# Score-stack rows on every second partition, repeated waits left out, and ScalarE's first table loaded at the start, in a transformer kernel on eight cores

## The chip, the cores and the metric

One Trainium2 chip, all 8 cores, each with the same program. Cores 0 to 3 are one die, 4 to 7 the other. The metric is the device time of the slowest core in microseconds (us); a kernel is launched once. Engines of a core: TensorE (PE; its weight loads are shown apart, as PEld), VectorE (DVE), ScalarE (ACT), GpSimd (POOL) and SyncE (SP). Here SP issues every DMA.

## What is computed

The input is x [2, 1024, 128]. First comes a layer norm, then a stack of four transformer layers beside a LoRA product, and then a second block of causal attention (16 heads of 64) beside a mixture of experts. The stretch that the change touches is the attention of the four layers (16 heads of 8, with a relative-position term):

```python
def _attn(xn, Wq, bq, Wk, bk, Wv, bv, Wo, bo, u):
    q = sh(xn @ Wq.T + bq)
    k = sh(xn @ Wk.T + bk)
    v = sh(xn @ Wv.T + bv)
    scores = jnp.einsum('bhqd,bhkd->bhqk', q, k)
    r = _pos_emb(S)
    rel = jnp.einsum('bhqd,ld->bhql', q + u[None, :, None, :], r)
    scores = (scores + _rel_shift(rel, S, S)) * HEAD_DIM ** (-0.5)
    ...
    p = jax.nn.softmax(scores, axis=-1)
    ctx = jnp.einsum('bhqk,bhkd->bhqd', p, v)
    return ctx @ Wo.T + bo
for l in range(N_LAYER):
    h = h + _attn(_ln(h, ln1_w[l], ln1_b[l]), ...)
    h = h + gelu(_ln(h, ln2_w[l], ln2_b[l]) @ W1[l].T + b1[l]) @ W2[l].T + b2[l]
```

## The kernel before, in words

Four cores compute the whole of one batch entry's four layers (1024 tokens), and in the second block each takes 2 of the 8 blocks of 128 tokens. The four layers go in chunks of 256 tokens (`CW`), 4 per layer, so `k` = 0 to 15 numbers a chunk of a layer; a unit `u` is one chunk with 4 of the 16 heads, so 64 units.

**The stack.** Scores are made by bf16 matmuls over 96 rows. Queries, keys and positions are each split into three bf16 parts (steps S1, S1R, S2, S2R), and the products of parts that matter are stacked along the partitions: `qst` holds the queries' rows, `kst` those of the keys and of the positions, and row r of one meets row r of the other. The parts are written to HBM (`scr`, step SW) and read back (step SR) in three groups a = 0, 1, 2, as each part is ready: group 0 loads 16 rows of `qst` and 8 of `kst`, group 1 32 and 16, group 2 48 and 24. A row is 16 heads x 256 tokens x 2 bytes = 8192 bytes, so a chunk's stack is 144 rows or 1.18 MB. The position rows of `kst` (50 rows, 0.41 MB per chunk) are loaded by step POSR for layers 0 and 1 alone. Two rows more, 96 and 97, carry the maximum of each query.

**The steps.** A is a scores product of which only the maximum is taken (PE L1022, L1026, with the mask at L1031; DVE L1371). MS (POOL) and M (PE L1037) turn a unit's maxima into a row, M2 copies it (DVE L1387) and SP loads it into `qst` (`qst<-nm`). B makes the scores again, transposed (PE L1050, mask L1056), ACT takes the exponential (L867), PV multiplies with the values (PE L1072) into `ctxb`, E copies it out (ACT L874), T turns it back (PE L1080). L1, Q and KV (PE L965; L994; L1001 and L1003) make the next chunk's queries, keys and values; X, O, L2, F1 and F2 are the rest of a layer. In the second block S, EX, TP, CV, XA and XT are the attention, UP (PE L1272, L1273, L1275) and DN (PE L1283) the experts.

**What sets the order.** `make_plan` lists all steps with estimated durations and dependences, and `in_order` puts them into one order by tables of numbers (`URGENCY`, `HEAD_START`, `STACK_IN` and others). Every engine does its part of each step in that one order. Each engine waits for its own next step: nothing overtakes. A wait is a `wait_ge` ahead of an instruction. The first one is carried by the instruction itself (on PE by its weight load); each further one is an instruction of its own. The first A of unit 0 waits for the stack and positions of chunk 0 (`stack_in0`, `pos_in0_0`), that of unit 4 for those of chunk 1.

Of the kernel before, what the change touches and what calls it, by code (L numbers as in the profile page):

```python
# [27 lines left out]
NT = S // P  # L28
TPC = 2
# [17 lines left out]
GROUPS = [(2, 2, 1, 80), (1, 4, 2, 48), (0, 6, 3, 0)]  # L47
PROWS = [(0, 24, 24), (24, 16, 64), (40, 10, 88)]
# [60 lines left out]
URGENCY = {'A': 1.42, 'B': 1.89, 'PV': 2.79, 'T': 2.87, 'E': 0.46, 'M': 4.1, 'M2': 1.07, 'S': 0.56, 'EX': 2.51, 'TP': 2.42, 'CV': 2.67, 'XA': 2.91, 'XT': 2.64, 'UP': 2.24, 'DN': 0.39, 'ROUTE': 1.58, 'WT': 1.97, 'Y': 0.82}  # L109
FIRST = 0.461  # L110
FIRST_STEPS = ("N1", "L1", "Q", "KV", "S1T", "S1", "S1R", "S2", "S2R", "SW", "SR")
HEAD_START = {'T': 0.49, 'X': 0.47, 'O': 0.08, 'N2': 0.71, 'L2': 0.37, 'F1': 0.57, 'F2': 0.17, 'N1': 0.42, 'L1': 1.16, 'KV': 0.09, 'M': 0.18, 'E': 0.49, 'S': -0.36, 'EX': 0.21, 'CV': -0.06, 'XA': 0.31, 'XT': -0.3, 'UP': 0.11, 'DN': -0.19, 'ROUTE': -0.85, 'WT': 0.05, 'Y': -0.85}
# [3 lines left out]
STACK_IN = 5.0  # L116
# [285 lines left out]
def build(nc, x_d, wall_d, vc_d, vb_d, wt_d, fb_d, ld_d, da_d, lu_d, ua_d, rot_d, pos_d,  # L402
# [3 lines left out]
    with ExitStack() as ctx:  # L406
# [108 lines left out]

        def bank_of(step):
            return bank[PLACE[step][0]]

        def take_bank(pe, step):

            b, use = PLACE[step]
            if use:
                pe.wait_ge(s(f"bank_free{b}"), use)
            return bank[b]

        def filled(eng, step):

            eng.wait_ge(s("bank_full"), ITEM[step] + 1)

        def emptied(eng, step):  # L530

            b, use = PLACE[step]
            eng.wait_ge(s(f"bank_free{b}"), use + 1)

        def all_emptied(eng, steps):
# [5 lines left out]
            for b, use in last.items():  # L541
                eng.wait_ge(s(f"bank_free{b}"), use + 1)
# [13 lines left out]
        def weights(eng, l):  # L556

            eng.wait_ge(s(f"weights_in{l}"), 48)

        def dense_weights(eng, l):  # L560

            eng.wait_ge(s(f"dense_in{l}"), 16)
# [14 lines left out]
        def split_rest(eng, step):  # L577
# [7 lines left out]
            if kind == "S1R":  # L585
                eng.wait_ge(s("part1"), SPLIT1[("S1", k)] + 1)
                eng.tensor_tensor(w3[:, buf], w3[:, buf], parts[:, buf, :, 0], ALU.subtract).then_inc(s(f"rest1_{buf}"), 1)
            if kind == "S2R":
                eng.wait_ge(s("part2"), SPLIT2[("S2", k)] + 1)
                if k >= 2:  # L590
                    eng.wait_ge(s(f"part2_out{buf}"), 32 * (k // 2))
# [7 lines left out]
        def routing(dve, part, route, n_route):  # L599
# [23 lines left out]
            if part == 1:  # L623
                dve.wait_ge(s("route_exp"), 1)
# [26 lines left out]
        def _(sp):  # L651
# [13 lines left out]
            for step in PLAN:  # L665
# [29 lines left out]
                if kind == "SW":  # L695
# [945 lines left out]
```

## Time and profile before

| | us |
|---|---|
| median of 3 runs (877.4 to 880.15) | 879.58 |
| the profiled execution, its own time | 878.48 |
| its span on the slowest core (core 1) | 876.7 |
| spans of the eight cores | 870.5 to 876.7 |
| PE busy | 790.1 (90%) |
| DVE busy | 586.1 (67%) |
| ACT busy | 500.5 (57%) |

A profile is one execution. Its times count from the first instruction of a core. Matmuls are pipelined, so a busy PE isn't PE at its peak. "Idle" with an arrow names what ended the idle time. The gap of 1.8 us between the span and the execution's time lies around the span.

### The profile page before, as it was taken

The numbers are of one execution on the slowest core, as the hardware profiler recorded it, in microseconds if no ns is written. First come the engines' busy times: TensorE is split into PE (matmuls) and PEld (weight loads), VectorE is DVE, ScalarE is ACT, GpSimd is POOL, SyncE is SP. The second block draws the span as 40 slices with busy tenths as digits, with TensorE's granted clock in tenths as the row PEclk, the third lists the DMA queues.
The fourth block names the chain that finished last, engine by engine and source line by source line (L and its number), as shares of the span: only waits on it lengthen the run. The fifth ranks groups of instructions, "written<-read, shape, count | busy, mean of one in ns | idle before, by whom it ended". The sixth has DMA issues, their size and how long they took to land.

```text
span 876.7 us, 19191 instructions; the slowest of 8 cores (870.5 to 876.7 us)
## 1 busy us (share of the span) xinstructions
PE 790.1 (90%) x7450; PEld 511.4 (58%) x7450; DVE 586.1 (67%) x1433; ACT 500.5 (57%) x729; POOL 148.3 (17%) x295
## 2 busy tenths in 40 slices
PE   3558998999999999999998999999999999888898
PEld 2324665556656565565554566666555667555587
DVE  4657777776576777778787877567877534377534
ACT  2103676665657656565666565757656774465553
POOL 3220142213013220121222212102201001000000
PEclk9757999999999999999999999999999999999999
DMA  4973173401211603030115130320400111000011
GB/s 104 190 136 67 30 165 73 83 2 37 47 50 32 133 24 61 2 83 2 50 42 105 43 59 10 76 97 2 83 1 2 41 41 32 25 1 1 1 44 49
DMA packets 35417, 46.64 MB, mean 53 GB/s; under 512 B 6746, under 2 KB 31216, under 8 KB 32368
## 3 DMA queue, kind: packets, MB, share of 16 engines
q1 hardware_dynamic: 35328, 45.42, 23.3%
q8 instruction: 60, 0.98, 0.5%
q14 instruction: 29, 0.24, 0.1%
HBM read 35.56 MB, written 9.57 MB: 51 GB/s over the span
## 4 chain that ended last, share of the span: by engine, by line
PE 61%; DVE 17%; issue 4%; ACT 3%; DMA 1%; SPq 0%; POOL 0%; DVEq 0%; ACTq 0%; POOLq 0%
PE ctxb L1072 12%; PE scores L1050 10%; PE bank L1022 8%; DVE mxb L1371 4%; DVE mxa L1371 4%; PE scores L1101 3%; PE bank L1110 3%; PE scores L1056 2%; PE bank L1031 2%; PE scores L1214 2%; PE bank L1238 2%; PE bank L1154 2%; PE bank L1144 2%; PE bank L1080 1%; PE bank L1223 1%
## 5 line engine op out<-in xcount | busy, mean ns | idle before, releaser
L867 ACT ACTIVATE prob<-scores 128x1024 f32<-128x1024 f32 x320 | 289.0, 938 | 194.2 <-PE scores L1050 108.3
L1371 DVE TENSOR_REDUCE mxa<-bank 128x1 f32<-128x512 f32 (+3 forms) x352 | 208.4, 635 | 74.9 <-PE bank L1031 74.0
L1022 PE MATMUL bank<-kst,qst 96*128 96x512 bf16 (+1 forms) x640 | 194.4, 346 | 17.8 <-DMA kst<-scr 9.0
L1050 PE MATMUL scores<-qst,kst 98*128 98x256 bf16 (+1 forms) x1280 | 188.6, 263 | 5.6 <-DMA qst<-nm 4.6
L1371 DVE TENSOR_REDUCE mxb<-bank 128x1 f32<-128x512 f32 x256 | 164.7, 682 | 27.3 <-PE bank L1022 26.5
L1072 PE MATMUL ctxb<-prob,vst 128*9 128x256 f32 (+1 forms) x2560 | 153.5, 359 | 0.0
L1050 PEld LDWEIGHTS scores<-qst,kst 98*128 98x128 bf16 x1280 | 116.8, 98 | 42.8 <-issue 6.6
L1022 PEld LDWEIGHTS bank<-kst,qst 96*128 96x128 bf16 x640 | 60.7, 98 | 82.1 <-issue 23.5
L1031 PE MATMUL bank<-identb,bmask 128*128 128x128 bf16 x512 | 101.1, 224 | 0.0
L1072 PEld LDWEIGHTS ctxb<-prob,vst 128*9 128x9 f32 x2560 | 55.1, 90 | 68.8 <-issue 28.2
L1056 PE MATMUL scores<-bmask,identb 128*128 128x256 bf16 x256 | 67.5, 276 | 0.0
L777 POOL TENSOR_SCALAR vare<-mv 128x2 f32<-128x2 f32 x40 | 10.1, 253 | 275.8 <-DVE mv L1297 275.7
L1031 PEld LDWEIGHTS bank<-identb,bmask 128*128 128x128 bf16 x512 | 51.4, 100 | 5.4 <-issue 0.3
L1026 PE MATMUL bank<-kst,qst 96*128 96x128 bf16 x256 | 47.7, 225 | 1.7 <-DMA kst<-scr 1.2
L800 POOL TENSOR_SCALAR mxs<-mxa 128x8 bf16<-128x8 f32 x64 | 16.1, 251 | 170.8 <-DVE mxa L1378 121.1
L965 PE MATMUL bank<-ident,xn 128*128 128x128 f32 x72 | 15.9, 304 | 28.1 <-DVE xn L1302 26.3
L1307 DVE TENSOR_TENSOR h<-bank,h 128x256 f32<-128x256 f32 x32 | 13.6, 424 | 35.6 <-PE bank L1110 24.3
L1110 PE MATMUL bank<-wall,hid 128*128 128x128 f32 x256 | 32.2, 279 | 1.9 <-DVE mxb L1371 1.9
L1101 PE MATMUL scores<-x2t,wall 128*128 128x256 f32 x128 | 31.8, 391 | 2.2 <-ACT x2t L826 2.1
L1110 PEld LDWEIGHTS bank<-wall,hid 128*128 128x128 f32 x256 | 29.9, 192 | 5.4 <-issue 3.8
L874 ACT ACTIVATE osb<-ctxb 128x256 f32<-128x256 f32 x64 | 24.5, 383 | 12.6 <-PE ctxb L1072 12.4
L786 POOL TENSOR_TENSOR h<-h,vb 128x256 f32<-128x256 f32 x32 | 23.2, 725 | 46.6 <-DVE xn L1302 26.7
(192 smaller groups left out, 1065.6 us busy)
## 6 DMA issues: line engine op xcount, KB each, us to landing
scr<-parts SPq DMA_DIRECT2D x48, 128.0 KB, 2.0
qst<-scr SPq DMA_DIRECT2D x16, 384.0 KB
qst<-scr SPq DMA_DIRECT2D x16, 256.0 KB
wall<-in_moe SPq DMA_DIRECT2D x14, 224.0 KB, 2.8
scr<-parts SPq DMA_DIRECT2D x48, 64.0 KB, 2.4
kst<-scr SPq DMA_DIRECT2D x16, 192.0 KB
wall<-in_wall SPq DMA_DIRECT2D x4, 576.0 KB, 6.2
qst<-scr SPq DMA_DIRECT2D x16, 128.0 KB
```

Of the source, the lines that this page charges most:

```text
L786: pool.tensor_tensor(h[:, span(k), :], h[:, span(k), :], row, ALU.add).then_inc(s("bias_added"), 1)
L867: act.activation(prob[:, e % PBUF, :, 0:w], scores[n % 2][:, :, 0:w], ACT.Exp, scale=SCALE0).then_inc(s("scores_free"), 1)
L874: act.activation(osb[:, u % 2, :], ctxb[:, 0:CW], ACT.Copy).then_inc(s("context_out"), 1)
L1022: mm = pe.matmul(out[:, 0:whole].rearrange("p (j t) -> p j t", t=CW), queries, kst[0:KDOT, l % 2, k0 // CW:(k0 + whole) // CW, head, :], s ...
L1026: mm = pe.matmul(out[:, whole:w], queries, kst[0:KDOT, l % 2, (k0 + whole) // CW, head, 0:w - whole], start=True, stop=not diagonal)
L1031: mm = pe.matmul(out[:, w - P:w], bmask[:, :], identb[:, :], start=False, stop=True)
L1050: mm = pe.matmul(scores[n % 2][:, r, 0:w], kst[0:KMAX, l % 2, st // TPC, g * GH + r, st % TPC * P:(st % TPC + 1) * P], qst[0:KMAX, c, g * ...
L1056: mm = pe.matmul(scores[n % 2][:, r - 1:r + 1, 0:P], identb[:, :], bmask[:, :].unsqueeze(1).to_broadcast([P, 2, P]), start=False, stop=True)
L1072: mm = pe.matmul(ctxb[32 * r:32 * r + HD0 + 1, CW - w:CW], vst[:, l % 2, st, g * GH + r, :], prob[:, n % PBUF, r, 0:w], start=(st == 0), s ...
L1101: mm = pe.matmul(scores[n % 2][:, m, :], wall[:, k // NC % 2, W1 + m * P:W1 + (m + 1) * P], x2t[:, k % 2, :], start=True, stop=True)
L1110: mm = pe.matmul(b[:, x * P:(x + 1) * P], hid[:, m, x * P:(x + 1) * P], wall[:, k // NC % 2, W2 + m * P:W2 + (m + 1) * P], start=(m == 0), ...
L1371: ins = dve.tensor_reduce(out, bank_of(step)[:, 0:n * w].rearrange("p (h t) -> p h t", h=n), AX_X, ALU.max)
```

## The change

It does four things:

1. The rows of a group lie on every second partition. Group 2 (`qst` 0 to 47, `kst` 0 to 23 before) takes the even rows 0 to 94 (`kst` 0 to 46), group 1 (48 to 79; 48 to 63) the odd rows 1 to 63 (1 to 31), group 0 (80 to 95; 80 to 87) the odd rows 65 to 95 (65 to 79). The position rows fill what is left of `kst`: 24 on 48 to 94, 16 on 33 to 63, 8 on 81 to 95, and the last 2 on 96 and 97 by a load of their own, so a POSR issues 4 loads instead of 3.
2. A helper `fresh` remembers for each engine the highest value of each semaphore that it has waited for, and a wait that asks no more is left out. Besides, the wait of the exponential for `context_done` (its buffer in `prob` is free) is taken out altogether. Waits on PE fall from 2289 to 1634, of which waits that are instructions of their own from 590 to 289; on ACT from 1145 to 697, and from 499 to 79.
3. ACT begins with an exponential of one column of `half`, and its table is loaded before any data is there.
4. Four tables of the planner change: `STACK_IN` (the time a stack load is reckoned with) from 5.0 to 4.0, and some entries of `URGENCY` and `HEAD_START` that the diff shows in part. The order of steps changes throughout.

```diff
-GROUPS = [(2, 2, 1, 80), (1, 4, 2, 48), (0, 6, 3, 0)]
-PROWS = [(0, 24, 24), (24, 16, 64), (40, 10, 88)]
+GROUPS = [(2, 2, 1, 65), (1, 4, 2, 1), (0, 6, 3, 0)]
+PROWS = [(0, 24, 48, 95), (24, 16, 33, 64), (40, 8, 81, 96), (48, 2, 96, 98)]
...
-STACK_IN = 5.0
+STACK_IN = 4.0
...
+        known = {}
+
+        def fresh(eng, name, value):
+
+            old = known.get((id(eng), name), 0)
+            known[id(eng), name] = max(old, value)
+            return value > old
...
         def filled(eng, step):
 
-            eng.wait_ge(s("bank_full"), ITEM[step] + 1)
+            if fresh(eng, "bank_full", ITEM[step] + 1):
+                eng.wait_ge(s("bank_full"), ITEM[step] + 1)
...
-                    for first, n, row in PROWS:
-                        load(kst[row:row + n, u, c].rearrange("p h t -> p (h t)").bitcast(F32),
+                    for first, n, row, end_ in PROWS:
+                        load(kst[row:end_:2 if n > 2 else 1, u, c].rearrange("p h t -> p (h t)").bitcast(F32),
                              pos_d[first:first + n, c], f"pos_in{u}_{c}")
...
-                    load(qst[row:row + queries * HD0, c].rearrange("p h t -> p (h t)"),
+                    load(qst[row:row + 2 * queries * HD0 - 1:2, c].rearrange("p h t -> p (h t)"),
                          rows_of[first * HD0:(first + queries) * HD0], f"stack_in{c}")
-                    load(kst[row:row + keys * HD0, l % 2, c].rearrange("p h t -> p (h t)"),
+                    load(kst[row:row + 2 * keys * HD0 - 1:2, l % 2, c].rearrange("p h t -> p (h t)"),
                          rows_of[6 * HD0:(6 + keys) * HD0], f"stack_in{c}")
...
+            if fresh(act, "half_set", 1):
+                act.wait_ge(s("half_set"), 1)
+            act.activation(zsum[:, 0:1], half[:, 0:1], ACT.Exp).then_inc(s("exp_table"), 1)
...
-                    act.wait_ge(s("scores_full"), n + 1)
+                    if fresh(act, "scores_full", n + 1):
+                        act.wait_ge(s("scores_full"), n + 1)
                     e = EXPS[step]
-                    if e >= PBUF:
-
-                        act.wait_ge(s("context_done"), e - PBUF + 1)
```

On PE, at the first A, with the waits. Before, the turning of chunk 2's normed rows (L965) stands ahead of the first A, and its Q right behind the first group:

```order
L965 MATMUL bank<-ident,xn 128x128 [waits bank_free2,ln_done]
L965 MATMUL bank<-ident,xn 128x128
L1026 MATMUL bank<-kst,qst 128x128 [waits bank_free0,pos_in0_0,stack_in0]
L1031 MATMUL bank<-identb,bmask 128x128
...
L1031 MATMUL bank<-identb,bmask 128x128
L994 MATMUL bank<-xt,wall 128x256 [waits bank_free1,bank_free2,weights_in0]
```

After (L1079 is the A product, L1084 its mask, L1014 the turning, L1045 the Q product):

```order
L1079 MATMUL bank<-kst,qst 128x128 [waits bank_free2,pos_in0_0,stack_in0]
L1084 MATMUL bank<-identb,bmask 128x128
...
L1084 MATMUL bank<-identb,bmask 128x128
L1014 MATMUL bank<-ident,xn 128x128 [waits bank_free1,ln_done]
L1014 MATMUL bank<-ident,xn 128x128
L1045 MATMUL bank<-xt,wall 128x256 [waits bank_free2,bank_free1]
```

Chunk 2's turning now stands behind the first two groups of A, and with it behind the wait for the stack.

On PE near the end, where the experts' first DN (L1283) comes. Before:

```order
L1275 MATMUL scores1<-wtt,wall 128x256
L1223 MATMUL bank0<-ident,prob 128x128 x4
L1283 MATMUL ctxb<-wall,w3 128x128
L1283 MATMUL bank2<-wall,w3 128x128
L1238 MATMUL bank1<-kst,qst 64x128 x8
L1272 MATMUL scores0<-w3,wall 128x256
```

After (L1299 is TP, L1314 CV, L1323 XA, L1354 UP, L1364 DN):

```order
L1354 MATMUL scores1<-wtt,wall 128x256
L1299 MATMUL bank0<-ident,prob 128x128 x4
L1314 MATMUL bank1<-kst,qst 64x128 x8
L1314 MATMUL bank0<-kst,qst 64x128 x16
L1323 MATMUL bank1<-ident,kst 128x128 x2
L1299 MATMUL bank0<-ident,prob 128x128 x4
L1299 MATMUL bank1<-ident,prob 128x128 x4
L1364 MATMUL ctxb<-wall,w3 128x128
```

Two CV, an XA and two TP now stand between the TP and the first DN, which waits for ACT's last exponentials.

## Rows read from the trace of the kernel before

**Rows 1.** The page: PE's busy time, and the granted clock in 40 slices of the span.

```profile
PE 790.1 (90%) x7450; PEld 511.4 (58%) x7450; DVE 586.1 (67%) x1433; ACT 500.5 (57%) x729; POOL 148.3 (17%) x295
PEclk9757999999999999999999999999999999999999
```

**Rows 2.** Stretches of core 1: length, busy time by engine (instructions), clock, DMA share, GB/s.

```profile
0.00:70.00 70.00, 30.23 (x156) 19.12 (x156) 37.97 (x107) 8.96 (x13) 20.07 (x47) 0.77 0.69 138
70.00:757.00 687.00, 657.45 (x6432) 417.78 (x6430) 483.38 (x1137) 427.94 (x577) 128.23 (x248) 1.00 0.22 51
757.00:877.00 120.00, 102.47 (x867) 74.52 (x865) 64.71 (x189) 63.62 (x140) 0.00 (x0) 0.98 0.06 18
```

**Rows 3.** Timeline of core 1, chunk 0: start, length, engine, line, instruction, idle before.

```profile
9.07 1.28 ACT L826 ACT_TABLE_LOAD   x1 [9.07 <-PE bank L965]
...
11.07 2.04 PE L994 MATMUL bank<-xt,wall 128*128 128x256 f32 x4 [1.66 <-ACT xt L826]
```

**Rows 4.** Timeline of core 1: group 2 of chunk 0's stack is issued; the first A.

```profile
25.72 0.42 SPq L653 DMA_DIRECT2D qst<-scr  x1
26.18 0.45 SPq L653 DMA_DIRECT2D kst<-scr  x1
...
33.99 0.29 PE L1026 MATMUL bank<-kst,qst 96*128 96x128 bf16 x1 [1.22 <-DMA kst<-scr]
```

**Rows 5.** Timeline of core 1: chunk 1's stack, first and last load; unit 4's first A.

```profile
38.44 0.32 SPq L653 DMA_DIRECT2D qst<-scr  x1
...
40.64 0.45 SPq L653 DMA_DIRECT2D kst<-scr  x1
...
51.68 0.40 PE L1022 MATMUL bank<-kst,qst 96*128 96x256 bf16 x1 [7.16 <-DMA kst<-scr]
```

**Rows 6.** Stretches of core 1, columns as in rows 2.

```profile
26.00:34.00 8.00, 0.69 (x3) 0.30 (x3) 4.19 (x14) 2.10 (x3) 3.12 (x4) 0.55 1.01 175
39.00:40.00 1.00, 1.00 (x16) 0.97 (x15) 0.96 (x3) 0.00 (x0) 0.05 (x1) 1.00 0.95 339
42.00:51.00 9.00, 2.26 (x22) 1.28 (x20) 3.74 (x7) 0.84 (x1) 2.64 (x2) 0.80 0.92 131
```

**Rows 7.** Timeline of core 1: chunk 2's group 2, chunk 3's positions, the maxima, the first B.

```profile
59.70 0.30 SPq L653 DMA_DIRECT2D qst<-scr  x1
...
60.55 1.33 SPq L653 DMA_DIRECT2D kst<-in_pos  x3
...
62.62 8.71 SPq L653 DMA_DIRECT2D qst<-nm  x12
...
69.38 0.61 PE L1050 MATMUL scores<-qst,kst 98*128 98x256 bf16 x2 [4.64 <-DMA qst<-nm]
```

**Rows 8.** Spans of two cores.

```profile
core 1: 876.7 us, clock 0.977
...
core 7: 870.5 us, clock 0.976
```

**Rows 9.** Timeline of core 7: the same two PE waits as in rows 5 and 7.

```profile
47.68 0.40 PE L1022 MATMUL bank<-kst,qst 96*128 96x256 bf16 x1 [3.75 <-DMA kst<-scr]
64.55 0.61 PE L1050 MATMUL scores<-qst,kst 98*128 98x256 bf16 x2 [3.81 <-DMA qst<-nm]
```

**Rows 10.** Timeline of core 1: the only later wait of PE for a stack.

```profile
460.18 0.45 SPq L653 DMA_DIRECT2D kst<-scr  x1
...
467.97 0.39 PE L1022 MATMUL bank<-kst,qst 96*128 96x512 bf16 x1 [1.84 <-DMA kst<-scr]
```

**Rows 11.** Timeline of core 1: steps that follow each other with their waits long fulfilled.

```profile
440.13 0.22 PE L1031 MATMUL bank<-identb,bmask 128*128 128x128 bf16 x1
...
440.19 0.28 PE L1050 MATMUL scores<-qst,kst 98*128 98x128 bf16 x2
...
447.10 3.60 ACT L867 ACTIVATE prob<-scores 128x1024 f32<-128x1024 f32 x4 [3.27 <-PE scores L1050]
```

**Rows 12.** Timeline of core 1: the first DN.

```profile
838.53 0.46 PE L1283 MATMUL ctxb<-wall,w 128*128 128x128 f32 x2 [1.21 <-ACT hid L936]
```

More of the change, by code:

```diff
@@ L556, in weights @@
         def weights(eng, l):
-            eng.wait_ge(s(f"weights_in{l}"), 48)
+            if fresh(eng, f"weights_in{l}", 48):
+                eng.wait_ge(s(f"weights_in{l}"), 48)
         def dense_weights(eng, l):
-            eng.wait_ge(s(f"dense_in{l}"), 16)
+            if fresh(eng, f"dense_in{l}", 16):
+                eng.wait_ge(s(f"dense_in{l}"), 16)
         def rows(b, n):
@@ L782, in add_row @@
             def add_row(step, k, l, which):
-                pool.wait_ge(s("ln_done"), TPC * (NORMED[step] + 1))
+                if fresh(pool, "ln_done", TPC * (NORMED[step] + 1)):
+                    pool.wait_ge(s("ln_done"), TPC * (NORMED[step] + 1))
                 row = vb[:, l % 2, which:which + 1, :].to_broadcast([P, TPC, D])
@@ L842, in _ @@
                     if step[1] >= 2:
-                        act.wait_ge(s("scores_full"), STEP_B[("F1", step[1] - 2)] + 1)
+                        if fresh(act, "scores_full", STEP_B[("F1", step[1] - 2)] + 1):
+                            act.wait_ge(s("scores_full"), STEP_B[("F1", step[1] - 2)] + 1)
                     affine(step, x2t, step[1], "ln2w", "ln2b")
@@ L927, in _ @@
                         w = EXTENT[slot] * P
-                        act.wait_ge(s("max1_ready"), n + 1)
+                        if fresh(act, "max1_ready", n + 1):
+                            act.wait_ge(s("max1_ready"), n + 1)
                         if j == 1:
                             for a in range(3):
-                                act.wait_ge(s(f"part{a}_out{(NK - 1) % 2}"), 32 * ((NK - 1) // 2 + 1))
+                                if fresh(act, f"part{a}_out{(NK - 1) % 2}", 32 * ((NK - 1) // 2 + 1)):
+                                    act.wait_ge(s(f"part{a}_out{(NK - 1) % 2}"), 32 * ((NK - 1) // 2 + 1))
                         if j >= 2:
@@ L959, in _ @@
         def _(pe):
-            pe.wait_ge(s("ident_set"), 3)
+            if fresh(pe, "ident_set", 3):
+                pe.wait_ge(s("ident_set"), 3)
             def transposes(step, src, k):
@@ L1278, in _ @@
                     j = step[1]
-                    pe.wait_ge(s("hidden"), 2 * (j + 1))
+                    if fresh(pe, "hidden", 2 * (j + 1)):
+                        pe.wait_ge(s("hidden"), 2 * (j + 1))
                     if j == 0:
-                        pe.wait_ge(s("scores1_free"), NU1)
+                        if fresh(pe, "scores1_free", NU1):
+                            pe.wait_ge(s("scores1_free"), NU1)
                     for x in range(SLOTS):
@@ L1299, in ln_apply @@
             def ln_apply(step, k, src, dst):
-                dve.wait_ge(s("ln_rstd"), STATS_OF[step] + 1)
+                if fresh(dve, "ln_rstd", STATS_OF[step] + 1):
+                    dve.wait_ge(s("ln_rstd"), STATS_OF[step] + 1)
                 for t in tiles(k):
@@ L1322, in _ @@
                 if kind == "SX":
-                    dve.wait_ge(s(f"x_in{step[1]}"), 16)
+                    if fresh(dve, f"x_in{step[1]}", 16):
+                        dve.wait_ge(s(f"x_in{step[1]}"), 16)
                     ln_stats(step, step[1], h)
@@ L1326, in _ @@
                     ln_apply(step, step[1], h, h)
-                    dve.wait_ge(s("ln_done"), TPC * (NORMED[step] + 1))
+                    if fresh(dve, "ln_done", TPC * (NORMED[step] + 1)):
+                        dve.wait_ge(s("ln_done"), TPC * (NORMED[step] + 1))
                     ln_stats(step, step[1], h)
@@ L1341, in _ @@
                     if k < NC:
-                        dve.wait_ge(s(f"rot_in{k}"), 16)
+                        if fresh(dve, f"rot_in{k}", 16):
+                            dve.wait_ge(s(f"rot_in{k}"), 16)
                     if k >= 2:
-                        dve.wait_ge(s(f"part3_{k % 2}"), k // 2)
-                    dve.wait_ge(s("bu_ready"), 2 * (l + 1))
+                        if fresh(dve, f"part3_{k % 2}", k // 2):
+                            dve.wait_ge(s(f"part3_{k % 2}"), k // 2)
+                    if fresh(dve, "bu_ready", 2 * (l + 1)):
+                        dve.wait_ge(s("bu_ready"), 2 * (l + 1))
                     filled(dve, step)
@@ L1502, in _ @@
                     j = step[1]
-                    dve.wait_ge(s("silu"), j + 1)
+                    if fresh(dve, "silu", j + 1):
+                        dve.wait_ge(s("silu"), j + 1)
                     if j >= 2:
-                        dve.wait_ge(s("down"), j - 1)
+                        if fresh(dve, "down", j - 1):
+                            dve.wait_ge(s("down"), j - 1)
                     b = score1[j % 2]
```

241 lines of the change are left out of this document (160 added, 81 removed).

## The prediction

> **What bounds the kernel now.** I read the page first, then stretches, then the timeline at each place where PE stands idle. PE is busy 90% of the span [rows 1], but not evenly. The stretches [rows 2] split the 877 us: 0 to 70 has PE busy 30.2 of 70, 70 to 757 has 657.5 of 687, 757 to 877 has 102.5 of 120. So 39.8 us of idle PE lie in the first 70, and 29.5 in the next 687. Work taken off an engine helps little in the middle, where PE is the bound; a microsecond by which the first B comes sooner should shift all that follows.
>
> What holds the start is a chain over ScalarE, HBM and the DMA queue. ACT's table load sits in it: PE's transposes are done at 9.07, the load takes 1.28, and PE's Q product starts only at 11.07 [rows 3]. Then PE waits for data three times: for chunk 0's stack, 1.22 before 33.99 [rows 4]; for chunk 1's stack, 7.16 before 51.68 [rows 5]; and for the row of maxima in front of the first B, 4.64 before 69.38 [rows 7], which is 2 KB per load but queued behind chunk 2's group 2 and chunk 3's positions, issued at 59.70 and 60.55.
>
> That these are waits for the speed of transfers, and not for their issue, the DMA columns show [rows 6]. In 39 to 40, when a dense weight load to all 128 partitions goes, the engines are 95% busy and move 339 GB/s, 357 at full share. In 42 to 51, when chunk 1's stack goes, they are 92% busy and move 131, 142 at full share. So a byte of the stack holds an engine 357 / 142 = 2.5 times as long. The 9 us at 131 GB/s are 1.18 MB, which is the stack's 144 rows of 8192 bytes: the stack takes 9.0 us. The difference between both kinds of load that the code shows is where rows lie: 128 partitions, against 48, 32, 24 or 16 neighbours.
>
> **The change, part by part.** All against the profiled execution (span 876.7, own time 878.48; the median is 1.1 above that).
>
> *Table load.* It moves to a time at which ACT has nothing to do; PE's Q waits for ACT alone. Gain 1.28 [rows 3], bounds 0 and 1.28. What is next late is the same chain, since the next steps on DVE, ACT and SP follow one from the other.
>
> The Trainium skill ("ScalarE: Activation LUTs", What ACT_TABLE_LOAD costs) puts a drain of about 1.38 us beside a load of 1.28, 2.66 together, for every switch. Here the load ends at 10.35 and PE's Q, with ACT's copy of xt between, starts at 11.07, so there is no room for such a drain; with it the sum would be 1.4 us larger.
>
> *Spread rows: the rate.* No row shows a load in the new layout. The bounds of its rate are the two above: as now (factor 1), and that of the dense load (2.5). The two loads of group 2 now reach into both halves of the partitions; group 1 stays in the lower half and group 0 in the upper, but each over twice as wide a stretch, and 128 partitions are not reached. I take 1.5, about the middle by ratio.
>
> - Chunk 0: groups 1 and 2, 120 rows or 0.98 MB, are what is late at 33.99. At 131 GB/s they take 7.5 us (the 7.8 from 26.18 to 33.99 agree [rows 4]); at factor 1.5 it is 5.0. The queue also carries other loads then, at a mean of 175 GB/s [rows 6], so I take 2.0 and not 2.5. Bounds 0 and 4.5.
> - Between the two stacks, chunk 1's positions: 0.41 MB, 3.1 us, at 1.5 it is 2.1. Gain 1.0, bounds 0 and 1.9.
> - Chunk 1: 9.0 us become 6.0. Gain 3.0, bounds 0 and 5.4. PE's work on chunk 0 begins 3.3 sooner too, so its wait shrinks from 7.16 by 1.0 + 3.0 to 3.2 and isn't used up.
> - The first B: chunk 2's group 2 (72 rows, 0.59 MB) and chunk 3's positions (0.41 MB), 1.0 MB together, stand before the maxima: 7.6 us at 131 GB/s become 5.1, gain 2.5. M itself comes when A is through, so the two need not move together. I take 2.0, bounds 0 and 4.64.
> - The later stack wait of 1.84 [rows 10]: its loads shrink by more than that, but the order around it is new. I take 1.0, bounds 0 and 1.84.
>
> How much this is by the port map is one sentence of the Trainium skill ("SBUF — State Buffer", Door 1): bits 4 to 2 and bit 6 of a partition's number pick one of 16 ports, and 0 to 63 reach no more of them than 0 to 31. By it the fullest port takes 4 rows and not 8 of the 48-row load, 2 and not 4 of the 16-row ones; an estimate from these counts, load by load, is a factor near 1.55, and the sum would be 0.5 us larger. The engine share in 42 to 51 agrees that something else than the engines' own rate is the limit there.
>
> *Extra loads.* Each POSR issues one more, 0.44 on SP (1.33 for three [rows 7]). The first has SP idle behind it, the third stands before loads that queue anyway. The second delays the write of chunk 1's parts and the fourth the first `qst<-nm`, which comes 0.74 after that POSR's end, 61.88 to 62.62. Cost 0, bounds 0 and 0.9.
>
> *Repeated waits.* On PE, B's first product starts 0.06 after the start of the mask product before it, though it carries a wait [rows 11]; a product of 128 columns takes that long, so a fulfilled wait on the instruction costs nothing. The waits that are instructions of their own lie on PE's queue, which runs ahead of the array. On ACT the four exponentials at 447.10 take 3.60 for a single one's 1.02 [rows 11], so they overlap although each has two waits. I take 0, bounds 0 and 3.
>
> *New order.* L1 and Q of chunk 2 now stand behind the first two groups of A. PE has nothing else before 33.99, so what they lose depends on when the stack lands: at 33.99 they would start 2 us later than now, at 30.7 they start about when they did. At the end, the first DN's wait of 1.21 for ACT's last exponentials [rows 12] gets two TP, two CV and an XA in front: gain 1.0, bounds 0 and 1.2. All else in the middle has PE at 96% in both orders, as far as dependences tell; I take 0, and 3 us either way for the range.
>
> Does a shift at the start reach the end? The cores of this one execution tell. Core 7 starts chunk 1 at 47.68 and its first B at 64.55 [rows 9], 4.83 before core 1 [rows 7]; its span is 6.2 shorter [rows 8]. So it carries through in full.
>
> The clock also hangs on this: 42 to 51 has a granted clock of 0.80 where 39 to 40 has 1.00 [rows 6], and the first five digits on the page dip to 5 [rows 1], one of two levels, 1.2 GHz, behind the idle stretches. A shorter wait can only help; DVE sets that pace, so I count nothing.
>
> The sum: 1.28 + 2.0 + 1.0 + 3.0 + 2.0 + 1.0 + 1.0 = 11.3 us. The first B comes at 69.38 - 9.3 = 60.1. The execution would take 878.48 - 11.3 = 867.2, and a median 1.1 more, 868.3; rounded, **868.0**.
>
> **The rivals.**
>
> *Full rate.* The stack loads reach the dense rate. The sum becomes 1.28 + 4.5 + 1.9 + 5.4, but chunk 0's A work of some 10.5 us (33.99 to 44.5) then limits, so that chunk 1 begins at best 1.28 + 4.5 + 7.16 = 12.9 sooner; with 4 more at the first B and 3 later, 20. Time 860. For it: the dense load's 339 GB/s. Against: the 32-row load stays in one half.
>
> *Given back.* The stacks land sooner, but chunk 2's and 3's own chains (three splits of 1.6 us each on POOL, writes, reads) come next, and half of the 9.3 is lost again as waits at the first B or behind it: 868 + 5 = 873. For it: chunk 2's group 2 was issued only at 59.70, 19 us behind chunk 1's. Against: core 7.
>
> *No faster loads.* All loads share 16 engines, and an engine has as many rows as before, 3 of the 48-row load. If the time per row is one of reading HBM or of the engine, it stays. Then the table's 1.28 and DN's 1.0 are left: 879.6 - 2.3 = 877.3. Against it stands the 2.5 [rows 6], from reads of the same HBM. The Trainium skill argues for this rival: "DMA: Bandwidth & Descriptors", Rules for kernel authors, says of two transfers to disjoint halves not to bother, since they serialize on the same engines.
>
> *Slower.* As the last, and L1 and Q of chunk 2, behind the wait for the stack, start 2 us later. Its parts, its stack, and with them the first B's queue come 2 later, and the new order elsewhere leaves PE 4 us more idle because a step waits in front of ready ones: 877.3 + 2 + 4 = 883. It decides from a stack that lands after 32.1, where L1 ran before.
>
> **How the numbers follow.** Forecast 864 to 871: 0.52. Given back, 871 to 876.5: 0.17. Full rate, 857 to 864: 0.14. No faster loads: 0.10. Slower: 0.07. The range that leaves out no more than 2 in 10 is **861 to 876**: it takes in most of full rate and all of given back. About 0.3% (2.6 us) is what a measurement of this kernel can tell from no change. Faster than 876.9: 0.52 + 0.17 + 0.14, and 0.03 of the third case, 0.86. Within: 0.08. Slower: 0.06.
>
> **What would show it.** In the new profile: no table load at 9, PE's Q at about 9.8; the first A at 30 to 31.5; unit 4's first A at 43 to 46, with a wait under 4; the first B at 58 to 62; the stretch of chunk 1's stack at about 200 GB/s with a share near 0.9. If GB/s over share stays near 142, the loads are no faster. If the first B is 9 sooner but the span isn't, it was given back. PE's groups should keep their means. The prediction is wrong if the middle, 70 to 757, takes over 3 us more or less from the first B on.

## The result and the profile after

| | before | after |
|---|---|---|
| median, us | 878.99 (877.23 to 880.15, 5 executions) | 868.97 (867.67 to 870.08, 6 executions) |
| profiled execution, its own time | 878.48 | 868.02 |
| span of core 1 | 876.7 | 866.2 |
| spans of the eight cores | 870.5 to 876.7 | 860.5 to 866.2 |

Here and below, executions in which the cores of one die ran longer at a lower granted clock are left out (one of the kernel before, at 978.64, here). The ratio is 0.9884, with a 95% interval of 0.9866 to 0.9902: about 10 us faster, where 868.0 had been forecast. The page, in the lines that answer to [rows 1]:

```profile
PE 795.5 (92%) x7450; PEld 518.5 (60%) x7450; DVE 586.7 (68%) x1433; ACT 501.8 (58%) x730; POOL 147.5 (17%) x295
PEclk9969999999999999999999999999999999999999
```

Stretches of core 1, which answer to [rows 2] and, with the last, to the chunk-1 stretch of [rows 6] (length, busy time of PE, PEld, DVE, ACT and POOL, PE's granted clock, DMA share, GB/s):

```profile
0.00:70.00 70.00, 43.17 (x243) 28.86 (x244) 45.46 (x124) 14.16 (x21) 20.80 (x48) 0.88 0.60 148
70.00:757.00 687.00, 655.87 (x6376) 418.28 (x6375) 481.72 (x1134) 428.98 (x580) 126.72 (x247) 0.99 0.18 50
...
37.00:44.60 7.60, 5.29 (x45) 3.67 (x43) 5.80 (x12) 1.69 (x2) 3.27 (x2) 1.00 0.93 192
```

PE's idle time in the first 70 us fell from 39.8 to 26.8. In the middle it did not fall (29.5 and 31.1). While chunk 1's stack lands, and with it rows of chunk 2's positions (7.6 us at 192 GB/s are 1.46 MB, the stack alone is 1.18), the engines are as full as before (0.93 against 0.92) and move 192 GB/s, 206 at full share. Before it was 142: a factor of 1.45 for rows of both kinds, where I took 1.5.

The start of core 1, from its timeline (start, length, engine, line, instruction, idle before), against [rows 3 to 5] and [rows 7]:

```profile
0.73 1.28 ACT L867 ACT_TABLE_LOAD   x1 [0.73 <-PEq L1736]
...
9.75 2.04 PE L1045 MATMUL bank<-xt,wall 128*128 128x256 f32 x4 [0.38 <-ACT xt L861]
...
29.51 0.29 PE L1079 MATMUL bank<-kst,qst 96*128 96x128 bf16 x1 [5.92 <-DMA kst<-scr]
...
44.65 0.28 PE L1075 MATMUL bank<-kst,qst 96*128 96x256 bf16 x1 [2.10 <-DMA kst<-scr]
...
58.33 0.60 PE L1106 MATMUL scores<-qst,kst 98*128 98x256 bf16 x2 [0.95 <-DMA qst<-nm]
```

| core 1 | before | foreseen | after |
|---|---|---|---|
| PE's first Q | 11.07 | 9.8 | 9.75 |
| first A | 33.99 | 30.7 | 29.51 |
| unit 4's first A (wait) | 51.68 (7.16) | 44.4 (3.2) | 44.65 (2.10) |
| first B | 69.38 | 60.1 | 58.33 |
| from the first B to the end of the span | 807.3 | 805.3 | 807.9 |

So on core 1 the start gave more than foreseen, 11.05 instead of 9.28, and what follows gave nothing where I had counted 2.0. Core 1 was the last to reach its first B before, at 69.38 where the mean of the eight cores was 67.1; after, the mean is 58.15. By the means the start gave 9.0, as foreseen, and what follows 1.4. The experiments show that this second amount is made of two opposite ones.

### The profile page after: what moved, and what is told of

Its sections match the earlier page's. It is cut to its first block, busy times and chain, and to the rows that moved or that the text cites. A ratio compares the mean times of both kernels' runs of the same rounds, so it can differ in the third digit from the quotient of the medians.

```text
span 866.2 us, 18358 instructions; the slowest of 8 cores (860.5 to 866.2 us)
## 1 busy us (share of the span) xinstructions
PE 795.5 (92%) x7450; PEld 518.5 (60%) x7450; DVE 586.7 (68%) x1433; ACT 501.8 (58%) x730; POOL 147.5 (17%) x295
## 4 chain that ended last, share of the span: by engine, by line
PE 72%; DVE 15%; ACT 5%; DMA 3%; issue 2%; SPq 2%; POOL 1%; DVEq 0%; POOLq 0%; ACTq 0%
PE ctxb L1132 13%; PE scores L1106 13%; PE bank L1075 11%; PE bank L1173 4%; PE scores L1163 4%; DVE mxa L1460 3%; DVE mxb L1460 3%; PE scores L1112 3%; PE bank L1084 3%; PE bank L1314 2%; PE bank L1141 2%; PE scores L1289 2%; ACT prob L908 2%; PE bank L1045 2%; SPq L672 2%
## 5 line engine op out<-in xcount | busy, mean ns | idle before, releaser
L1460 DVE TENSOR_REDUCE mxa<-bank 128x1 f32<-128x512 f32 (+3 forms) x352 | 208.4, 634 | 59.5 <-PE bank L1084 58.4
L1075 PEld LDWEIGHTS bank<-kst,qst 96*128 96x128 bf16 x640 | 60.1, 99 | 73.6 <-issue 24.9
L1084 PE MATMUL bank<-identb,bmask 128*128 128x128 bf16 x512 | 101.3, 225 | 0.0
L1084 PEld LDWEIGHTS bank<-identb,bmask 128*128 128x128 bf16 x512 | 51.7, 101 | 4.6 <-issue 0.3
L1079 PE MATMUL bank<-kst,qst 96*128 96x128 bf16 x256 | 47.8, 225 | 6.2 <-DMA kst<-scr 5.9
L1173 PE MATMUL bank<-wall,hid 128*128 128x128 f32 x256 | 34.9, 294 | 1.8 <-DVE mxb L1460 0.9
L1173 PEld LDWEIGHTS bank<-wall,hid 128*128 128x128 f32 x256 | 32.9, 207 | 4.6 <-issue 2.7
L1014 PE MATMUL bank<-ident,xn 128*128 128x128 f32 x72 | 16.1, 307 | 19.6 <-DVE xn L1385 19.0
```

The costliest lines, as they stand in the source:

```text
L1075: mm = pe.matmul(out[:, 0:whole].rearrange("p (j t) -> p j t", t=CW), queries, kst[0:KDOT, l % 2, k0 // CW:(k0 + whole) // CW, head, :], s ...
L1079: mm = pe.matmul(out[:, whole:w], queries, kst[0:KDOT, l % 2, (k0 + whole) // CW, head, 0:w - whole], start=True, stop=not diagonal)
L1084: mm = pe.matmul(out[:, w - P:w], bmask[:, :], identb[:, :], start=False, stop=True)
L1173: mm = pe.matmul(b[:, x * P:(x + 1) * P], hid[:, m, x * P:(x + 1) * P], wall[:, k // NC % 2, W2 + m * P:W2 + (m + 1) * P], start=(m == 0), ...
L1460: ins = dve.tensor_reduce(out, bank_of(step)[:, 0:n * w].rearrange("p (h t) -> p h t", h=n), AX_X, ALU.max)
```

## The experiments

Three stretches of each profiled execution are compared below: up to the first B, from there to the last B of layer 3 ("layers"), and the rest ("second block"). They are means over cores 4 to 7, read from each core's timeline. In some of these executions the other four cores had a granted clock of 0.95 to 0.97 from 700 on, where it was mostly 0.98 or 0.99 elsewhere; this is why only four are used. Ratios are those of the whole time to the kernel before on the same chip.

| kernel | rows | table | waits | order | ratio (95%) | to first B | layers | second block |
|---|---|---|---|---|---|---|---|---|
| before | | | | | 1 | 66.6 | 648.9 | 157.1 |
| rows_only | new | | | | 0.9921 (0.9893 to 0.9949) | 59.2 | 648.9 | 158.5 |
| old_all_waits | new | new | | | 0.9886 (0.9864 to 0.9908) | 59.5 | 648.8 | 158.0 |
| old_pe_waits | new | new | PE's | | 0.9881 (0.9852 to 0.9910) | 58.3 | 648.4 | 156.9 |
| no_numbers | new | new | new | | 0.9847 (0.9822 to 0.9872) | 57.9 | 646.4 | 156.4 |
| all_but_numbers (the same kernel) | new | new | new | | 0.9853 (0.9828 to 0.9879) | 58.8 | 645.9 | 156.2 |
| ctx_wait | new | new | all but one | | 0.9855 (0.9833 to 0.9877) | 58.3 | 646.2 | 156.0 |
| after | new | new | new | new | 0.9884 (0.9866 to 0.9902) | 57.8 | 649.1 | 156.2 |
| no_rows | | new | new | new | 0.9992 (0.9978 to 1.0006) | 65.0 | 651.1 | 156.7 |
| numbers_only | | | | new | 1.0052 (1.0033 to 1.0070) | 66.0 | 652.8 | 157.9 |
| old_pos_early | new | new | new | | 0.9830 (0.9804 to 0.9855) | 56.1 | 646.2 | 156.1 |
| pos_ahead (the same kernel) | new | new | new | | 0.9831 (0.9808 to 0.9855) | 56.9 | 647.7 | 157.1 |
| inputs_ahead | new | new | new | | 0.9824 (0.9802 to 0.9847) | 56.1 | 645.7 | 156.1 |

The two pairs of the same kernel show how far one profile can be trusted: they differ by up to 0.9 in the first stretch, 1.5 in the second and 1.0 in the third.

### The rows alone, and all but the rows

```diff
-GROUPS = [(2, 2, 1, 80), (1, 4, 2, 48), (0, 6, 3, 0)]
-PROWS = [(0, 24, 24), (24, 16, 64), (40, 10, 88)]
+GROUPS = [(2, 2, 1, 65), (1, 4, 2, 1), (0, 6, 3, 0)]
+PROWS = [(0, 24, 48, 95), (24, 16, 33, 64), (40, 8, 81, 96), (48, 2, 96, 98)]
```

This and its four lines at the loads, on the kernel before, is rows_only. The same taken out of the changed kernel is no_rows.

> The kernel before with the rows on every second partition and nothing else; steps stand in the old order. Theory (the loads' rate is what the start waits for, and the spread rows raise it about 1.5 times): the first B comes 6 to 8 us sooner than 69.38, unit 4's first A at 45 to 48, the time falls by 7 to 9 us, to 870 to 872. Rival (the gain came with the new order of steps, and the rate matters only together with it): the time stays within 3 us of 879. Rival (SP's longer issues eat the rate): the stack's bytes per share rise to about 200 GB/s, but SP's loads start later and the time falls by less than 5 us.

> The changed kernel with its rows put back on neighbouring partitions (3 position loads per chunk instead of 4). Theory: it loses what the rows gave, 8 to 9 us, so 877 to 878; first A at 32 to 33, unit 4's first A at 50 to 51, first B at 67 to 69. Rival (the rows give less than half, the rest is order, waits and table): 869 to 873.

Measured: rows_only 871.52 against 878.67, no_rows 878.06. Alone the rows are worth 0.8%, some 7 us; on top of the rest they are worth 1.1% (0.9992 against 0.9884), some 9.5 us. Both sit in the start: the first B comes 7.4 and 7.2 us sooner. The rate theory holds, and the rivals fall by which the rows count only together with the new order, lose their gain to SP's longer issues, or give less than half. In no_rows the waits for the stack are back, on core 1:

```profile
30.80 0.29 PE L1079 MATMUL bank<-kst,qst 96*128 96x128 bf16 x1 [8.14 <-DMA kst<-scr]
...
48.21 0.39 PE L1075 MATMUL bank<-kst,qst 96*128 96x256 bf16 x1 [4.71 <-DMA kst<-scr]
...
65.36 0.61 PE L1106 MATMUL scores<-qst,kst 98*128 98x256 bf16 x2 [4.21 <-DMA qst<-nm]
```

These are up to 2 us earlier than the 32 to 33, 50 to 51 and 67 to 69 that I had expected, and no_rows stays at 878 nonetheless: something behind the first B costs what the rest gains ahead of it.

### The new order alone, and all but the new order

```diff
-STACK_IN = 5.0
+STACK_IN = 4.0
```

With the entries of `URGENCY` (CV, XA) and `HEAD_START` (L1, UP, DN, ROUTE, WT), on the kernel before, this is numbers_only: eight numbers in three tables. The changed kernel with the old values is no_numbers: it has the instructions of PE in the order of the kernel before.

> The kernel before with the planner's new numbers alone (STACK_IN, URGENCY, HEAD_START), so in the new order, with contiguous rows, all waits and the late table. Theory: 1 us for the first DN's wait and nothing else, 876 to 880; from the first B to the end about 806, as the kernel before has 807.3. Rival (the new order makes the gain): 872 or less. Rival (chunk 2's turning and Q, now behind the stack that lands at 34, delay the start): first B at 71 to 72, time 880 to 883.

> The changed kernel in the old order of steps (rows, waits and table stay). Theory: 1 us more than the changed kernel, 869 to 871; first B at 59 to 61. Rival (the new order is what lets the faster loads count): 873 or more. Rival (the new order cost what the start gained): 866 or less.

Measured: numbers_only 883.24 against 878.67, no_numbers 865.68. The new order costs 0.5% alone, and 0.4% on top of the rest (0.9884 against 0.9847). That is 3 to 5 us. It was expected to give 1. My theory falls, in both runs, and so do the rivals by which the order makes the gain; the one by which it costs what the start gained has its number. The table says where the cost lies: in the layers, 646.4 against 649.1 (the six kernels in the old order without the repeated waits have 645.7 to 647.7), and not in the start or in the second block. The waits of PE from 58 to the last B, on core 5, in no_numbers (engine, line, waited for: us in all, times, longest):

```profile
PE bank L1014 <- DVE xn L1385: 4.8, 11, 0.9
PE bank L1141 <- ACT osb L916: 3.4, 11, 0.6
...
PE bank L1075 <- DVE nm L1477: 1.6, 3, 0.6
```

and in the changed kernel:

```profile
PE bank L1014 <- DVE xn L1385: 5.4, 12, 1.1
PE bank L1075 <- DVE nm L1477: 5.2, 11, 1.0
...
PE bank L1141 <- ACT osb L916: 1.3, 6, 0.3
```

In the new order an A product comes eleven times instead of three to a bank that still holds the row of an M, which DVE has yet to copy out (`nm`, L1477), and waits 5.2 us for that instead of 1.6. The T products wait 2.1 less. That is the largest new wait, but these rows alone don't sum to 2.7; how the rest is spread was not taken apart, nor which of the eight numbers brings it. So it is shown that the new order costs 3 to 5 us, and in part only by which waits.

The 1 us at the first DN wasn't there either. Core 1 of the changed kernel, against [rows 12]:

```profile
829.24 1.28 ACT L982 ACT_TABLE_LOAD   x1
...
830.53 0.69 ACT L982 ACTIVATE hid<-ctxb,nmax 128x512 f32<-128x512 f32 x1
...
832.12 0.46 PE L1364 MATMUL ctxb<-wall,w 128*128 128x128 f32 x2 [1.62 <-ACT hid L982]
```

DN waits 1.62 where it waited 1.21, although two TP, two CV and an XA now stand ahead of it. ACT's last exponentials stand behind the copies of just those steps (the x1 and x2 of L985 and L991 in its queue) and behind a table load of 1.28, so the steps that were to fill the gap hold up its end too.

### The waits

old_all_waits is no_numbers with every wait back, old_pe_waits leaves repeated ones out on PE alone, ctx_wait puts back only the exponential's own:

```diff
             known[id(eng), name] = max(old, value)
-            return value > old
+            return True
...
                     e = EXPS[step]
+                    if e >= PBUF:
+                        act.wait_ge(s("context_done"), e - PBUF + 1)
```

(old_pe_waits returns `value > old or eng is not nc.tensor`; ctx_wait has the second part alone.)

> Spread rows and early table, all waits as before, old order of steps. It stands between rows_only (871.5) and no_numbers (865.7), which leave 5.8 us for table and waits together. Theory (the waits cost 3 to 5 us, spread thinly over the chains between engines): 869 to 871, and it grows against no_numbers by some 0.3 us per 250 products through the layers and faster in the second block. Rival (the early table gives it nearly all, by a changed start): 866 to 867.

> As no_numbers, but repeated waits are left out on PE alone; ACT, DVE, POOL and SP keep theirs, and the exponential its wait for context_done. Theory (PE's extra wait instructions of 51 ns stand in chains from ACT and DVE to PE): near no_numbers, 865.5 to 867.5. Rival (ACT's waits, above all that of each exponential for context_done, lengthen the chain from scores to PV): near old_all_waits, 869 to 871.

> The same kernel as no_numbers, again, so that the three beside it can be held against it on one chip: ratio to the kernel before 0.982 to 0.987.

> As no_numbers, with the exponential's wait for context_done put back and nothing else. On the four cores whose clock was undisturbed, ACT's, DVE's, POOL's and SP's waits together were worth 2.9 us of span (863.5 against 860.6). Theory (it is this wait, which stands in all of the 320 exponentials, in the chain from scores to PV): 2 to 3 us more than all_but_numbers. Rival (it is the repeated waits of ACT and DVE on f32 chains such as L1014 and L1163): within 1 us.

Measured: 871.48 (0.9886) with all waits, 870.88 (0.9881) without PE's, on one chip, where the kernel before had 882.08. On another chip, all_but_numbers had 0.9853 (0.9828 to 0.9879) and ctx_wait 867.59, 0.9855 (0.9833 to 0.9877). The theory of old_pe_waits (865.5 to 867.5) falls, and so does that of ctx_wait (2 to 3 us). The waits together are worth 0.9886 less 0.9850, about 0.35% or 3 us; by the stretches of cores 4 to 7 it is 1.6 ahead of the first B, 2.4 in the layers and 1.6 in the second block, 5.6 in all. The intervals of the ratios just overlap, and the first and third stretch differ little more than the same kernel does from itself. What shows that it isn't 0 is a part of the layers that repeats from core to core and chip to chip: the second fourth of the B products takes 165.5 in every kernel with all waits and the old order (before, rows_only, old_all_waits) and 164.6 in every one without, the last fourth 150.5 and 150.0.

The exponential's wait for `context_done`, which stood ahead of 316 of the 320 exponentials, costs nothing: ctx_wait has 164.6 and 150.0 too, and its ratio is that of its neighbour. With it ACT has 384 wait instructions of its own, without it 68. What costs is the repeated waits. In the trace PE has 540 such instructions down to 284, ACT 239 to 68 besides the 316 of the exponentials, DVE 209 to 125, POOL 117 to 99 (so the trace holds other numbers than the counts given with the change: the kernel before has 540 on PE and 555 on ACT, the changed one 282 and 69). By whole stretches PE's removal gave 2.8 us of the 5.6 and the others' 2.8. But of PE's only 0.4 lies in the layers; there the others gave 2.0 of 2.4, and in the two fourths that repeat, old_pe_waits has 165.2 and 150.5, which is 0.3 of 1.4 for PE. By the ratios too nearly all of it comes with the others. So in the layers it is mostly the repeated waits of ACT, DVE and POOL that cost; how it divides in the start and in the second block, and among the three, stays open.

### Where a load's rows lie, by itself

probe is the changed kernel, and behind its output SP loads rows of 8192 bytes into `qst`, four loads of a layout and then a wait; then pairs, two loads of all 128 partitions, and two whole stacks in either layout.

```diff
+            for part in PROBES:
+                both(*[(part, c) for c in range(NC)])
+            both(((0, 32, 1), 0), ((64, 96, 1), 0), ((0, 32, 1), 1), ((64, 96, 1), 1))
+            both(((0, 32, 1), 0), ((32, 64, 1), 0), ((0, 32, 1), 1), ((32, 64, 1), 1))
+            both(((0, 128, 1), 0), ((0, 128, 1), 1))
```

> The changed kernel, and behind its output SP loads rows of 8192 bytes from scr into the stack's place in several layouts, four loads each and then a wait, so that each layout's rate is measured by itself; the time as a whole is some 150 us longer and says nothing. Port theory (a load goes as fast as its rows are spread over both halves): 48 rows on even partitions take half the time of 48 neighbours; 16 on odd 65 to 95 half that of 80 to 95; 32 on odd 1 to 63 the same as 48 to 79, and 32 neighbours 0 to 31 the same; two loads of 32 rows on 0 to 31 and 64 to 95 half the time of 0 to 31 and 32 to 63; a whole stack takes a third less in the new layout. Rival (an engine serves each of its rows at its own rate): all times go by the rows alone, and none of these pairs differs. Rival (neighbours themselves collide): 32 rows on 1 to 63 beat 32 on 0 to 31 too.

Stretches of core 1, each from the first packet of a layout to the end of its last (columns as above; the clock is PE's, which has nothing to do there). Two layouts more aren't shown: 32 on 0 to 31, 5.1 us, and 16 on every sixth partition, 2.8. In this order: 48 neighbours (0 to 47), 48 on even 0 to 94, 32 neighbours (48 to 79), 32 on odd 1 to 63, 32 on every third, 16 neighbours (80 to 95), 16 on odd 65 to 95, the pair 0 to 31 with 64 to 95, the pair 0 to 31 with 32 to 63, all 128, two stacks as before, two stacks as after.

```profile
872.90:883.30 10.40, 0.00 (x0) 0.00 (x0) 0.00 (x0) 0.00 (x0) 0.00 (x0) 0.56 0.96 151
885.60:891.70 6.10, 0.00 (x0) 0.00 (x0) 0.00 (x0) 0.00 (x0) 0.00 (x0) 0.50 0.92 255
893.30:898.30 5.00, 0.00 (x0) 0.00 (x0) 0.00 (x0) 0.00 (x0) 0.00 (x0) 0.50 0.93 210
900.40:905.50 5.10, 0.00 (x0) 0.00 (x0) 0.00 (x0) 0.00 (x0) 0.00 (x0) 0.50 0.92 201
914.50:919.40 4.90, 0.00 (x0) 0.00 (x0) 0.00 (x0) 0.00 (x0) 0.00 (x0) 0.50 0.72 209
920.70:924.60 3.90, 0.00 (x0) 0.00 (x0) 0.00 (x0) 0.00 (x0) 0.00 (x0) 0.50 0.95 134
927.30:930.00 2.70, 0.00 (x0) 0.00 (x0) 0.00 (x0) 0.00 (x0) 0.00 (x0) 0.50 0.67 191
936.30:941.20 4.90, 0.00 (x0) 0.00 (x0) 0.00 (x0) 0.00 (x0) 0.00 (x0) 0.50 0.84 214
942.80:947.80 5.00, 0.00 (x0) 0.00 (x0) 0.00 (x0) 0.00 (x0) 0.00 (x0) 0.50 0.93 210
949.60:955.60 6.00, 0.00 (x0) 0.00 (x0) 0.00 (x0) 0.00 (x0) 0.00 (x0) 0.50 0.89 347
957.00:976.30 19.30, 0.00 (x0) 0.00 (x0) 0.00 (x0) 0.00 (x0) 0.00 (x0) 0.50 0.89 123
978.30:990.80 12.50, 0.00 (x0) 0.00 (x0) 0.00 (x0) 0.00 (x0) 0.00 (x0) 0.50 0.83 188
```

Core 5: 32 on every third, where 32 neighbours take 5.0, and the pair 0 to 31 with 64 to 95, where the other pair takes 4.9:

```profile
906.70:910.70 4.00, 0.00 (x0) 0.00 (x0) 0.00 (x0) 0.00 (x0) 0.00 (x0) 0.50 0.90 262
927.90:932.60 4.70, 0.00 (x0) 0.00 (x0) 0.00 (x0) 0.00 (x0) 0.00 (x0) 0.50 0.90 223
```

Two stacks take 12.5 us instead of 19.3 on core 1, a factor of 1.54; on the mean of the eight cores it is 12.1 instead of 18.2, a factor of 1.51. The loads of 48 rows gain, 10.4 to 6.1 us for four, and those of 16 rows, 3.9 to 2.7. The stack's loads of 24 and 8 rows, and its 16 rows of `kst`, were not timed by themselves. For 32 rows neighbours in both halves (48 to 79), odd rows in the lower half and 0 to 31 are alike, 5.1 on the mean; every third row, which core 1 shows at 4.9, takes 4.0 to 4.9 and 4.4 on the mean. The rival by which an engine serves each row at its own rate falls, since 48 rows differ; so does the one by which neighbours collide, since 32 neighbours take no longer than 32 odd rows. The pair in both halves was expected to take half the time and doesn't: 4.9 against 5.0 here, 4.7 against 5.1 on the mean of the cores. So a load gains by how its own rows lie, and hardly by another load going to the other half beside it. Nor is it the two halves as such: the 16 odd rows stay in the upper half and gain, and the 32 neighbours lay in both already.

By the Trainium skill ("SBUF — State Buffer", Door 1) the fullest port of a load takes 8 rows of the 48 neighbours, 4 of the spread 48, 4 of any 32 except every third (3), 4 and 2 of the 16. Added up over the six loads of a stack that is 28 and 18, an estimated factor of 1.56, and the trace agrees with 1.54 on core 1 and 1.51 on the mean. Load by load the trace agrees in the order only: four rows on the fullest port go with 6.1, 5.0 and 3.9 us for 48, 32 and 16 rows. That the pairs are nearly alike agrees with the Trainium skill ("DMA: Bandwidth & Descriptors", Rules for kernel authors), that two transfers to disjoint halves serialize.

The price is on SP. Four issues of 48 rows, in the old layout and in the new:

```profile
872.00 1.72 SPq L793 DMA_DIRECT2D qst<-scr  x4
```

```profile
884.28 2.39 SPq L793 DMA_DIRECT2D qst<-scr  x4
```

### The positions and inputs ahead of time

In the changed kernel SP has become a part of the chain at the start. Core 1:

```profile
24.47 0.75 SPq L672 DMA_DIRECT2D h<-in_x  x1
...
24.88 0.84 ACT L892 ACTIVATE parts<-w 128x768 bf16<-128x768 f32 x1 [4.84 <-DVE w L598]
25.27 2.60 SPq L672 DMA_DIRECT2D kst<-in_pos  x4
...
27.91 0.89 SPq L672 DMA_DIRECT2D scr<-parts  x2
```

Chunk 1's first parts are made at 25.72 and written from 27.91 on, since the positions' four issues take 2.60; three took 1.33 to 1.41 before. Before that, on the other hand, SP and the DMA engines have nothing to do for a while. Stretches of the same core, columns as above:

```profile
10.00:12.00 2.00, 2.00 (x5) 1.57 (x6) 0.06 (x1) 0.00 (x0) 0.60 (x1) 1.00 0.02 8
12.00:14.00 2.00, 1.50 (x6) 1.10 (x4) 1.67 (x5) 0.00 (x0) 0.00 (x0) 1.00 0.00 0
```

Two kernels, both no_numbers otherwise, use that:

```diff
-        step(("POSR", 0, c), .2 + c, [("DGE", 1.1)], [("ROT", c)] + ([stack_asked[c - 1]] if c else []))
+        step(("POSR", 0, c), .2 + c, [("DGE", 1.1)], [("POSR", 0, c - 1)] if c else [("ROT", 0)])
```

is old_pos_early and, again, pos_ahead. inputs_ahead changes SP's queue alone:

```diff
+            early = [("POSR", 0, 0), ("POSR", 0, 1), ("IN", 2), ("ROT", 2), ("POSR", 0, 2), ("IN", 3), ("ROT", 3)]
+            rest = [x for x in PLAN if x not in early]
+            at = rest.index(("ROT", 1)) + 1
-            for step in PLAN:
+            for step in rest[:at] + early + rest[at:]:
```

> As no_numbers, but the positions of chunks 1 to 3 for layer 0 are loaded right behind those of chunk 0, while SP and the DMA engines have nothing to do (10 to 16 us); the order of PE, DVE, ACT and POOL is unchanged. If SP's issues (2.6 us per chunk's positions) and the queue are on the chain of the start, chunk 1's writes are issued 2.5 sooner, its stack lands 2 to 4 sooner, and the time is 862 to 864. Rival (the early loads push back chunk 0's stack): 866 or more.

> The same kernel as old_pos_early, again, beside all_but_numbers. Its undisturbed cores had spans 2.3 us shorter (858.3 against 860.6): 1.5 to 3 us less than all_but_numbers. Rival (what it gains by the first B is given back): within 1 us.

> As no_numbers; in SP's queue alone the positions of chunks 1 and 2 and the input and rotation loads of chunks 2 and 3 stand ahead of chunk 0's writes, while the positions of chunk 3 stay. Chunk 1's parts then find SP free: in old_pos_early chunk 0's last stack load was followed by 1.2 us of such loads. Theory: chunk 1's stack lands about 1 us sooner than there, unit 4's first A at 41 to 42, and the time is within 1 us of pos_ahead, since by then PE and DVE work at chunk 0's A. Rival (the early queue fills and chunk 0's stack lands later): 1 us or more slower than pos_ahead.

Measured, ratios to the kernel before: old_pos_early 866.15, 0.9830 (0.9804 to 0.9855); pos_ahead 865.41, 0.9831 (0.9808 to 0.9855); inputs_ahead 864.43, 0.9824 (0.9802 to 0.9847), beside all_but_numbers with 0.9853. Core 1 of inputs_ahead:

```profile
25.27 4.71 SPq L672 DMA_DIRECT2D scr<-parts  x6
```

```profile
56.04 0.61 PE L1109 MATMUL scores<-qst,kst 98*128 98x256 bf16 x2 [0.41 <-DMA qst<-nm]
```

The writes of chunk 1 follow at once, and the first B of cores 4 to 7 comes at 56.1 on the mean, 1.8 sooner than in no_numbers; the span there is 858.0 against 860.7 and 861.0. But pos_ahead has 861.7: its first B comes 1.0 sooner than in no_numbers, and its layers take 1.3 longer, where the same kernel as old_pos_early had a span of 858.4. All three intervals overlap those of no_numbers and all_but_numbers. So that the first B comes sooner is shown, and that the whole time falls from 0.985 to 0.983 or 0.982 is likely and not shown. (old_pos_early was expected at 862 to 864. It has 866.15, but on a chip where the kernel before has 882.08; by its ratio it would have 863.7 on the chip of no_numbers.) Against the changed kernel, 0.9824 against 0.9884, inputs_ahead is 5 us less, and these intervals don't overlap. It has the lowest ratio here, and is the change without its new order, with SP's queue rearranged.

## Why the prediction was right, and where it wasn't

The time, its sign and its size came as forecast, 868.97 for 868.0. Not every step did.

**Spread rows: right.** A factor of 1.5 was taken; it is 1.45 in the kernel and 1.5 by itself. The reason given beside it was not quite right: of group 2's two loads only that of `qst` reaches both halves, `kst`'s 24 rows end at 46; and the loads of 16 rows gain inside one half. The sum of 8.0 ahead of the first B compares with 7.2 and 7.4 for the rows alone. The rivals "full rate" and "no faster loads" fall by the probe: 188 GB/s is neither 347 nor 123. The later wait of 1.84 [rows 10] is gone: from 80 on the changed kernel's core 1 waits for a stack for 0.4 in all.

**Table load: right on PE, smaller at the end.** PE's Q starts 1.32 sooner, as foreseen by 1.28. By the first B 0.7 is left on the mean of eight cores between rows_only and old_all_waits (59.99 and 59.31), and nothing on cores 4 to 7. That is within what the same kernel differs from itself. The ratios, 0.9921 and 0.9886, are further apart than 1.28 us would make them, but their intervals overlap, and rows_only scatters from 868.49 to 877.15. So the table's share of the whole time is not shown.

**Extra loads: the step failed.** I put a fourth position load at 0.44, saw that the second of these steps delays the write of chunk 1's parts, and counted 0 of a range of 0 to 0.9. The four take 2.60, 1.2 more than three, because each spread load takes longer to issue, and every stack load does too (0.60 on the mean of chunk 0's six after, 0.43 before). On a queue that has no idle time from 22 to 32 that counts. Moving these loads away, in old_pos_early and pos_ahead, brought the first B 1.8 and 1.0 sooner than in no_numbers. That moved all four issues and their transfers, so it bounds from above what the longer issue costs; no run has the fourth load alone. In my total it was hidden: the first A came 1.2 sooner than foreseen, and unit 4's first A 0.25 later.

**Repeated waits: the step failed.** I argued that a fulfilled wait is free, from single pairs of instructions [rows 11], and took 0 of a range of 0 to 3. For the exponentials, which the second of those rows shows, that was right: ctx_wait costs nothing. Elsewhere the waits cost 3 us by ratios and 5.6 by stretches, of which 2.4 in the layers. A possible reason, which no run here takes apart, is that they stand where one engine hands over to the next and nothing queued hides them.

**New order: the step failed, with the wrong sign.** I took 1.0 for DN and 0 for the middle. DN gave nothing, and the layers cost 2.7. What I had called 3 us either way was the other way, as numbers_only shows by itself with 1.0052. The *slower* rival had named this mechanism, "a step waits in front of ready ones", at 4 us; its place was not the start (first A at 33.42 in numbers_only, not 2 us late) but the layers, and there above all an A that needs the bank of an M.

The last two nearly cancel: minus 3 to 6 for the waits, of which up to 4 behind the first B, and plus 3 for the order. That is why what follows the first B came out at 807.9 against 807.3 on core 1 (and 1.4 less than before on the mean of the cores), near the 805.3 that I had for other reasons. So the closeness of the total, 868.97 for 868.0, is luck in part: its largest term, the rows, was right, and two terms put at 0 and 1 were each some 3 us off in opposite directions.

**Does a shift at the start reach the end? Yes**, as core 7 had suggested [rows 8, 9]: from before to rows_only the first B moves 7.4 and the layers' length not at all, 648.9 in both. Its second block is 1.4 longer, but between no_rows and the changed kernel, which differ by the same rows, it is 0.4 shorter. "Given back" falls.

## What to carry to other kernels

Where a load is slow while the DMA engines show a high share, look at which partitions its rows go to, load by load: it is each single load that must be spread, and its longer issue must be paid for on a queue that has the time. A wait that is long fulfilled isn't always free: 316 of them ahead of exponentials cost nothing, some 530 other wait instructions cost over 2 us in the layers alone. Time them before taking them as 0. When a change brings new scheduling numbers with it, time it with the old ones too: here the best part of the change was its code, and about a quarter of its gain (0.9884 against 0.985) was lost by its tables.

## What I had not expected

- Issuing a load depends on its layout: 1.72 us for four loads of 48 neighbouring rows, 2.39 on every second partition.
- 32 rows take the same time as neighbours and on every second partition, 5.0 and 5.1 us for four loads, while 16 neighbours take 3.9, nearly as long as twice the rows.
- Kernels whose PE instructions stand in the same order and whose repeated waits are all left out agree, in stretches that no DMA holds, to 0.1 us of 165 from chip to chip (164.59, 164.55, 164.57, 164.56 for the second fourth of the B products), so that even half a microsecond of waits shows there, far below what whole times can tell.
